# Score products of a head as one 96-row matmul, with k and v products ahead of the attention loop

### Which function is being tuned?

```python
def _L0_xattn_ref(q, k, v, mask, Wq, bq, Wk, bk, Wv, bv, Wo, bo):
    ...
    qh = heads(q, Wq, bq)
    kh = heads(k, Wk, bk)
    vh = heads(v, Wv, bv)
    scores = jnp.einsum('bhqd,bhkd->bhqk', qh, kh) / math.sqrt(DK)
    scores = jnp.where(mask == 0, jnp.float32(-1000000000.0), scores)
    weights = jax.nn.softmax(scores, axis=-1)
    out = jnp.einsum('bhqk,bhkd->bhqd', weights, vh)
    out = out.transpose(0, 2, 1, 3).reshape(b, -1, H * DK)
    return out @ Wo.T + bo
...
x = x + _L0_xattn_ref(_layernorm(x, axis=-1), ctx_1024, ctx_1024, ...)
x = x + _L0_ffn_ref(_layernorm(x, axis=-1), ...)
```

### What was edited?

- Each head's three partial score products become one matmul over 96 rows. Its stationary operand is a stack of q's hi, hi and lo (32 rows each), its moving operand a stack of k's hi, lo and hi, for 128 keys. A unit has four such matmuls of 128 columns, one for each head, in place of three of 512.
- The stacks qs and ks are written by transfers inside SBUF, issued by SyncE: twelve of 32 partitions for each group of four heads, so 48 in a block for q, and 24 in all for k. The block-diagonal key tiles, with the memsets and the partial writes that filled them, are gone.
- Two q groups of the next block (kind next) are computed in each block instead of one (q0), and STEPS is laid out anew.
- All k and v products stand ahead of the first block, with their evictions. The first unit waits for the stack of k group 0 as well.

```diff
 STEPS = {
-    0: [], 1: [("q", 1, 0, 4)], 2: [("q", 2, 0, 1)], 3: [("q", 2, 1, 3)], 4: [("q", 2, 3, 4), ("o", 1, 0, 1)],
-    5: [], 6: [("o", 0, 0, 2), ("o", 1, 1, 2), ("o", 0, 2, 4)], 7: [("q", 3, 0, 2)], 8: [("o", 1, 2, 4)],
-    9: [("q", 3, 2, 4), ("x", 0, 0, 4)], 10: [("x", 1, 0, 4)], 11: [("x", 2, 0, 4), ("x", 3, 0, 4)],
-    12: [("o", 2, 0, 2)],
-    13: [("o", 2, 2, 3), ("q0", 0, 0, 2), ("o", 2, 3, 4), ("q0", 0, 2, 3), ("o", 3, 0, 1), ("q0", 0, 3, 4)],
-    14: [("o", 3, 1, 4)], 15: [],
+    0: [("q", 2, 0, 2)], 1: [("q", 2, 2, 4)], 2: [("q", 3, 0, 2)], 3: [("q", 3, 2, 4)],
+    4: [("o", 0, 0, 2)], 5: [("o", 0, 2, 4)], 6: [("o", 1, 0, 2)], 7: [("o", 1, 2, 4)],
+    8: [("o", 2, 0, 2)], 9: [("o", 2, 2, 4), ("x", 0, 0, 4), ("x", 1, 0, 4)], 10: [("x", 2, 0, 4), ("x", 3, 0, 4)],
+    11: [("o", 3, 0, 1), ("next", 0, 0, 2)], 12: [("next", 0, 2, 4)], 13: [("o", 3, 1, 3)],
+    14: [("o", 3, 3, 4), ("next", 1, 0, 1)], 15: [("next", 1, 1, 4)],
 }
+NEXT = 2
 
 W_SLOTS = {10: 0, 11: 1, 12: 2, 13: 3, 14: 4, 15: 5}
 JOBS = [(slot, kind, which) for slot in range(UNITS) for kind, which, _, end in STEPS[slot] if end == KC]
 
 PV_SLOTS = {3: 3, 7: 0, 11: 1, 15: 2}
 STATS_SLOTS = {0: 0, 1: 1, 2: 2, 3: 3}
-RSTD_SLOT = 5
-APPLY_SLOTS = {6: 0, 7: 1, 8: 2, 9: 3}
-BIAS_SLOTS = {1: 0, 4: 1, 7: 2, 8: 3}
-
-K_SLOTS = {2: 3}
-K_OUT_SLOTS = {0: 2, 2: 3}
-KBD_HI_SLOTS = {1: 2, 3: 3}
-KBD_LOW_SLOTS = {0: 1, 4: 2, 8: 3}
-V_SLOTS = {5: 0, 9: 1}
+RSTD_SLOT = 4
+APPLY_SLOTS = {5: 0, 6: 1, 7: 2, 8: 3}
+BIAS_SLOTS = {1: 0, 3: 1, 5: 2, 7: 3}
+
 WO_SLOTS = {6 + n: n for n in range(2 * KC)}
-N_PRO = TILES + 1
+N_PRO = TILES + NEXT
+STACK = 3 * DK
+COPIES = 16 * 3 * 4
...
+    def stacked(self, c):
+
+        return self.at(2 * COPIES, COPIES * (c // 2 + 1))
...
-        kbd_hi = sb("kbd_hi", [P, B, GROUPS, 4 * KEYS], F32R)
-        kbd_lo = sb("kbd_lo", [P, B, GROUPS, 4 * KEYS], F32R)
+        ks = sb("ks", [STACK, GROUPS, 4, B * KEYS], F32R)
+        qs = sb("qs", [STACK, 2, 4, BLOCK], F32R)
...
+            def stack_k(first, end, sem_):
+
+                sp.wait_ge(k_hi_done, end)
+                for j in range(4):
+                    own = slice(j * DK, (j + 1) * DK)
+                    for part in (0, 2):
+                        sp.dma_start(ks[part * DK:(part + 1) * DK, first:end, j, :].bitcast(F32),
+                                     k_hi[own, first:end, :].bitcast(F32)).then_inc(sem_, 16)
+                sp.wait_ge(k_lo_done, end)
+                for j in range(4):
+                    own = slice(j * DK, (j + 1) * DK)
+                    sp.dma_start(ks[DK:2 * DK, first:end, j, :].bitcast(F32),
+                                 k_lo[own, first:end, :].bitcast(F32)).then_inc(sem_, 16)
+
+            def stack_q(c, hi_no, job, units):
+
+                n = c % 2
+                wait(sp, scored, units)
+                sp.sem_inc(q_free_seen, 1)
+                sp.wait_ge(job_hi, hi_no + 1)
+                for j in range(4):
+                    own = slice(j * DK, (j + 1) * DK)
+                    for part in range(2):
+                        sp.dma_start(qs[part * DK:(part + 1) * DK, n, j, :].bitcast(F32),
+                                     qT_hi[own, n, :].bitcast(F32)).then_inc(in_qs[n], 16)
+                sp.wait_ge(job_out, job + 1)
+                for j in range(4):
+                    own = slice(j * DK, (j + 1) * DK)
+                    sp.dma_start(qs[2 * DK:3 * DK, n, j, :].bitcast(F32),
+                                 qT_lo[own, n, :].bitcast(F32)).then_inc(in_qs[n], 16)
+
+            stack_k(0, 1, in_ks[0])
+            stack_q(0, TILES, TILES, 0)
+            stack_k(1, GROUPS, in_ks[1])
+            stack_q(1, TILES + 1, TILES + 1, 0)
...
+                def stack(kind, c):
+
+                    job, hi_no = next(x[2:4] for x in blk.jobs() if x[:2] == (kind, c))
+                    stack_q(c, hi_no, job, blk.at(UNITS, TILES * (c - 1) + (UNITS if kind == "next" else 0)))
+
+                stack("q", 2)
+                if not blk.first:
+                    store(0)
...
+                stack("q", 3)
                 if not blk.first:
-                    store(0)
                     store(1)
                 for t in range(TILES):
 
@@ -403,8 +440,13 @@
                     residual(1)
                     store(2)
                     residual(2)
+                if not blk.last:
+                    stack("next", 0)
+                if not blk.first:
                     store(3)
                     residual(3)
+                if not blk.last:
+                    stack("next", 1)
...
-                    pe.wait_ge(job_out, blk.q_ready(c))
+                    pe.wait_ge(in_qs[c % 2], blk.stacked(c))
                 tok = slice(t * P, (t + 1) * P)
-                three(S_BANK[u % 2][:, :], qT_hi[:, c % 2, tok], qT_lo[:, c % 2, tok],
-                      kbd_hi[:, blk.batch, c, :], kbd_lo[:, blk.batch, c, :], True, True).then_inc(scored, 1)
+                keys = slice(blk.batch * KEYS, (blk.batch + 1) * KEYS)
+                for j in range(4):
+                    last = pe.matmul(S_BANK[u % 2][:, j * KEYS:(j + 1) * KEYS], qs[:, c % 2, j, tok],
+                                     ks[:, c, j, keys], start=True, stop=True)
+                last.then_inc(scored, 1)
...
             k_product(1)
+            for t in range(TILES):
+                job_steps(t, JOB_BANK[t % 3], t - 2, "x", t, 0, KC, ready=t + 1)
+            k_product(2)
+            k_product(3)
             pe.wait_ge(wq_ready, KC // 2)
             pe.wait_ge(wq_split, KC)
             pe.wait_ge(job_out, TILES)
-            job_steps(TILES, JOB_BANK[TILES % 3], TILES - 2, "q0", 0, 0, KC)
-            k_product(2)
-            pe.wait_ge(k_ready, 2)
+            for c in range(NEXT):
+                job_steps(TILES + c, JOB_BANK[(TILES + c) % 3], TILES + c - 2, "next", c, 0, KC)
+            pe.wait_ge(in_v, 16)
+            v_product(0)
+            pe.wait_ge(k_ready, GROUPS)
+            v_product(1)
+            pe.wait_ge(in_ks[0], COPIES)
 
             def attention(blk):
                 for u in range(UNITS):
-                    if blk.first and u % TILES == 0:
-                        pe.wait_ge(kbd_ready, 4 * (u // TILES + 1))
+                    if blk.first and u == TILES:
+                        pe.wait_ge(in_ks[1], COPIES)
                     scores(blk, u)
...
-                    if blk.first and u in K_SLOTS:
-                        k_product(K_SLOTS[u])
-                    if blk.first and u in V_SLOTS:
-                        if u == min(V_SLOTS):
-                            pe.wait_ge(in_v, 16)
-                        v_product(V_SLOTS[u])
                     if blk.pv(u):
...
-            def q_hi(job, src, c, units):
+            def q_hi(job, src, c, staged):
                 act.wait_ge(job_done, job + 1)
-                wait(act, scored, units)
+                wait(act, in_qs[c % 2], staged)
...
+            def k_high(c):
+                act.wait_ge(k_ready, c + 1)
+                act.activation(k_hi[:, c], k_raw[:, c].rearrange("p b k -> p (b k)"), ACT.Copy).then_inc(k_hi_done, 1)
+
+            k_high(0)
             for t in range(TILES):
                 x_hi(t, JOB_BANK[t % 3], t)
             act.wait_ge(in_wq, 16)
             for k in range(KC // 2):
                 act.activation(wq_hi[:, k, :], wq_raw[:, k, :], ACT.Copy).then_inc(wq_hi_done, 1)
-            act.wait_ge(made, 3)
-            act.wait_ge(k_ready, 1)
-            for j in range(4):
-                act.activation(head(kbd_hi, j, 0), k_head(j, 0), ACT.Copy).then_inc(kbd_first_hi, 1)
+            for c in range(1, GROUPS):
+                k_high(c)
             act.wait_ge(in_cols, 48)
-            q_hi(TILES, JOB_BANK[TILES % 3], 0, 0)
+            for c in range(NEXT):
+                q_hi(TILES + c, JOB_BANK[(TILES + c) % 3], c, 0)
...
-            def kbd_low(c):
-
-                for j in range(4):
-                    if c == 0:
-                        dve.wait_ge(kbd_first_hi, j + 1)
-                    else:
-                        dve.wait_ge(kbd_hi_done, 4 * (c - 1) + j + 1)
-                    dve.tensor_tensor(head(kbd_lo, j, c), k_head(j, c), head(kbd_hi, j, c).bitcast(F32),
-                                      ALU.subtract).then_inc(kbd_ready, 1)
-
-            for t in range(TILES):
-                normalise(t, 1)
+            def k_low(c):
+                dve.wait_ge(k_hi_done, c + 1)
+                dve.tensor_tensor(k_lo[:, c], k_raw[:, c].rearrange("p b k -> p (b k)"), k_hi[:, c].bitcast(F32),
+                                  ALU.subtract).then_inc(k_lo_done, 1)
+
+            normalise(0, 1)
+            normalise(1, 1)
+            k_out(0)
+            normalise(2, 1)
+            k_out(1)
+            normalise(3, 1)
+            k_low(0)
             for t in range(TILES):
                 x_lo(t, JOB_BANK[t % 3], t)
-            k_out(0)
```

(81 more changed lines are left out.)

### What did one profiled run look like?

How to read it: one execution, slowest core, us unless ns; L and a number is a source line. 1 busy time by engine, 2 the same in 40 slices (tenths; PEclk the granted TensorE clock), 3 DMA queues, 4 the chain that set the end, 5 groups by cost and what they waited for, 6 DMA issues and landing times.

```text
span 1131.3 us, 16504 instructions
## 1 busy us (share of the span) xinstructions
PE 1113.0 (98%) x5348; PEld 891.2 (79%) x5348; DVE 567.2 (50%) x1048; ACT 430.9 (38%) x1415; POOL 343.1 (30%) x354
## 2 busy tenths in 40 slices
PE   8999999999999999999999999999999999999998
PEld 7667777777777778888888888888888888888887
DVE  6988888787887843343234224224224224224222
ACT  3798888788788841111111111111111111111110
POOL 5665545455464679912002002002002001000100
PEclk9999999999999999999999999999999999999999
DMA  9012121221214235211002003003003003001000
GB/s 325 12 37 75 55 96 53 90 74 47 84 48 140 94 98 182 75 49 63 1 19 93 0 0 111 0 0 111 0 0 111 0 0 111 0 0 62 14 1 37
DMA packets 46184, 67.00 MB, mean 59 GB/s; under 512 B 4272, under 2 KB 17072, under 8 KB 46128
## 3 DMA queue, kind: packets, MB, share of 16 engines
q1 hardware_dynamic: 45696, 66.34, 17.5%
q10 hardware_dynamic: 432, 0.01, 0.0%
HBM read 49.56 MB, written 16.78 MB: 59 GB/s over the span
## 4 chain that ended last, share of the span: by engine, by line
PE 78%; issue 7%; POOL 6%; DVE 5%; ACT 3%; DMA 0%; POOLq 0%; DVEq 0%; ACTq 0%
PE bank L452 24%; PE bank L454 24%; PE bank L453 24%; POOL pr L951 4%; ACT pr L683 2%; PE bank L495 2%; PE bank L467 2%; PE bank L508 1%; POOL res L942 1%; DVE neg_max L867 1%; DVE sc L860 1%; DVE xn L759 1%; POOL sc L945 0%; DVE stats L749 0%; ACT pT L675 0%
## 5 line engine op out<-in xcount | busy, mean ns | idle before, releaser
L733 ACT ACTIVATE h_raw<-bank,b_col 128x512 f32<-128x512 f32 x128 | 88.3, 691 | 592.7 <-PE bank L454 592.7
L886 DVE CAST h_hi<-h_raw 128x512 fp32r<-128x512 f32 x128 | 63.8, 499 | 456.3 <-ACT h_raw L733 456.3
L683 ACT ACTIVATE pr<-sc,neg_max 128x128 f32<-128x128 f32 x512 | 200.7, 399 | 49.9 <-DVE neg_max L867 49.9
L452 PE MATMUL bank<-w_chunk,h_lo 128*128 128x512 f32 x512 | 200.5, 392 | 0.0
L454 PE MATMUL bank<-w_chunk,h_hi 128*128 128x512 f32 x512 | 199.4, 389 | 0.0
L452 PE MATMUL bank<-xT_hi,w_chunk 128*128 128x512 f32 x512 | 199.4, 389 | 0.0
L454 PE MATMUL bank<-xT_hi,w_chunk 128*128 128x512 f32 x512 | 199.2, 389 | 0.0
L453 PE MATMUL bank<-w_chunk,h_hi 128*128 128x512 f32 x512 | 199.2, 389 | 0.0
L453 PE MATMUL bank<-xT_lo,w_chunk 128*128 128x512 f32 x512 | 199.2, 389 | 0.0
L951 POOL TENSOR_TENSOR pr<-pr,row_inv 128x512 f32<-128x512 f32 x128 | 133.4, 1042 | 174.6 <-DVE row_inv L847 174.3
L942 POOL TENSOR_TENSOR res<-res,b_row 128x512 f32<-128x512 f32 x32 | 45.5, 1453 | 403.8 <-DMA res<-x_between 403.7
(11 more groups left out here) (70 smaller groups left out, 1490.4 us busy)
## 6 DMA issues: line engine op xcount, KB each, us to landing
xn<-in_x SPq DMA_DIRECT2D x32, 256.0 KB, 2.8
res<-in_x SPq DMA_DIRECT2D x32, 256.0 KB, 3.1
x_between<-res SPq DMA_DIRECT2D x32, 256.0 KB, 2.0
xn<-x_between SPq DMA_DIRECT2D x32, 256.0 KB, 2.7
w_stage<-in_w SPq DMA_DIRECT2D x32, 256.0 KB, 3.0
res<-x_between SPq DMA_DIRECT2D x32, 256.0 KB, 3.6
out<-res SPq DMA_DIRECT2D x32, 256.0 KB, 2.1
mask_sb<-in_mask SPq DMA_DIRECT2D x8, 256.0 KB, 3.2
```

Of the source, the lines that this page charges most:

```text
L452: pe.matmul(out_ap, a_lo, b_hi, start=start, stop=False)
L683: last = act.activation(pr[:, t, j, :], sc[:, t, j, :], ACT.Exp, bias=neg_max[:, t, j:j + 1], accum_out=row_sum[:, t, j:j + 1])
L733: act.activation(h_raw[:, m % 2, :], UP_BANK[m % 2][:, :], ACT.Relu, bias=b1_col[:, m:m + 1]).then_inc(relued, 1)
L886: dve.tensor_copy(h_hi[:, m % 2, :], h_raw[:, m % 2, :]).then_inc(hi_done, 1)
```

### What were the times without the change?

| | us |
|---|---|
| median of three executions (1134.33 to 1135.5) | 1134.42 |
| span of the profiled execution | 1131.3 |
| TensorE matmuls busy in it (98%) | 1113.0 |
| TensorE weight loads busy (79%) | 891.2 |
| VectorE busy (50%) | 567.2 |
| ScalarE busy (38%) | 430.9 |
| GpSimd busy (30%) | 343.1 |

### Did it help?

Change in run time: +4.7%.

The changed kernel takes 1187.78 us (median of four, 1186.7 to 1191.65) against 1134.6 us: a ratio of 1.0474, with a 95% interval from 1.0459 to 1.0489. It is 53 us slower. The profiled execution, the longest of the four, took 1191.65 us and has a span of 1189.8 us.

The account below looks back on a forecast made before the run. TensorE was taken to bound the attention part: 1134.4 us, less 17 us for seven blocks at 2.5 us each, plus 3 us net for the prologue, gave 1120 us, between 1103 and 1160.

Parts of the forecast that it names:

- TensorE bounds the attention part: Attention blocks: in about 46 us TensorE is busy for 45.24, ScalarE for 38.87, VectorE for 39.23, so TensorE's savings count.
- A narrow matmul costs 0.11 us: Scores of a unit: four new matmuls take 0.44 us in place of 0.68, saving 0.24 us, 31 us in 128 units.
- A narrow rounded matmul may run at the unrounded rate: Rival, scores: 0.90 instead of 0.68 us a unit, kernel about 1165 us; three chances in ten, late stacks included.
- Late stacks: Q stacks asked for late, after slot 12; counted within the slower rival's three chances in ten, with no time given.
- ScalarE and VectorE let 2.5 of the 3.9 us of a block through: Attention blocks: these two engines, at 39 of 42.4 us, limit the gain to 2.5 us in each of seven, 17 us.
- Waits at block starts are within the 2.5 us: Block starts: waits there are covered by the 2.5 us gain counted for each block, with no term of their own.
- The size of an issue: SyncE's queue: 0.48 us a transfer, so twelve for a group of heads take 5.8 us and 48 in a block 23.
- The prologue costs 3 us net: Ahead of the first block: moved k and v products and the second q group add 3 us net.

### Why was the prediction wrong?

The prediction was 1120 us, faster, with a range of 1103 to 1160; the kernel took 1187.8 against 1134.6 us. The main cause is the building of the stacks by transfers: TensorE stands still until the last of a stack has landed. With the x transposes spread over four slots, and the order of the products so held the same, the kernel took 1194.3 us with the transfers and 1125.2 us with none. The transfers cost 69 us (TensorE waited 64 us for stacks in the first of the two), and without them the kernel is 9 us faster than the one before. The order that the changed kernel has takes 6.5 us less than the spread one.

**TensorE bounds the attention part: right.** When its score products became cheaper and nothing waited for transfers, blocks 2 to 7 went from 48.1 to 45.3 us each, with TensorE busy for 43.1 of the 45.3.

**A narrow matmul costs 0.11 us, so a unit (the scores of four heads for 128 rows) saves 0.24 us: right.** Four took 0.40 us to the next instruction where three wide ones had taken 0.68, and the four transposes behind them 0.37 instead of 0.35: 0.26 us saved. The Trainium skill, in "TensorE: Matmul & The Clock Gate" under "LDWEIGHTS (loading the stationary operand)", gives a weight load its number of columns over 1.2 in ns, so 107 ns for 128 columns by that estimate. The 0.10 us measured for each narrow matmul lies close to it, while a quarter of the 0.23 us of a 512-column one would be 0.06; that the load sets this pace is not shown by a run.

**A narrow rounded matmul may run at the unrounded rate, 0.90 us for a unit: did not happen.** The kernel did end on the slower side, but not by this way. Late stacks were named beside it, without a price.

**ScalarE and VectorE let 2.5 of the 3.9 us of a block through, 17 us in seven blocks: right in size, once nothing waits for transfers.** Without them six blocks were 17 us shorter and the last 1 us. TensorE's busy time in a block fell by 4 us (from 47.1 to 43.1), of which 2.8 came through. What held back the rest were waits for VectorE, 1.5 us in a block for oT_lo and 0.7 for the sum of the output projection; none for ScalarE is among them. The size is in part luck: a stretch of 46 us had been taken for a block, which was 48.1 us long, so TensorE would need 44.2 us after the saving and not 42.4 (46 less 3.9 is 42.1).

**"Waits at block starts are within the 2.5 us": this step failed.** The prediction gave the stacks no term of their own in the sum. It priced one at its issues alone, 5.8 us, with nothing for the landing, and had seen that the first stack of the next block is asked for after slot 12. From the end of slot 12, about 244.3 us in the block shown in the trace, it is 2.3 us to the end of the eviction, 6.9 us for eleven issues and 2.0 us from the start of the twelfth to its landing: 11.2 us, against 8.6 us of other work that TensorE had. By the prediction's own price it is 2.3 and 5.8, 8.1 us, and nothing would have waited; so the step failed by the lead time, 9.0 us from eviction to stack where it had 5.8. TensorE stood still for the other 2.6 us at each block start, and for 5.8 and 4.2 us at two points of the first block. In the whole trace it waited 36 us for stacks. Taking the loop's transfers away alone gave 25 us (1187.8 to 1162.7). Doubling the number of issues at the same bytes cost 194 us, so the price is that of the issues. The Trainium skill, in "DMA: Bandwidth & Descriptors" under "Rules for kernel authors", says to coalesce many small transfers into a large one, since under 64 KB one pays mostly overhead. The runs agree: a transfer of 32 KB held the queue for 0.63 us and one of 64 KB for 0.62, and both landed 2.0 us after their issue.

**The size of an issue: 0.62 us, not 0.48.** The rate was read from four loads of 256 KB from HBM and taken for copies inside SBUF of 32 partitions. It was also at the low end for such loads: another four in the same prologue took 0.60 us each, and in the changed kernel the ones that had taken 0.48 took 0.57.

**The new order of products: left out of the sum.** It puts two x transposes (of the next rows) into each of two slots, where TensorE then waits 2.0 us for VectorE's sum of the output projection and 1.8 us for its xT_lo in each block. With no q transfers in the loop, one x transpose in each of four slots took the time from 1162.7 to 1132.5 us, 30 us. With the transfers in, the same step cost 6.5 us: the bunched order loses time of its own, and it shortens the wait for the stack at a block start by a little more, from 7.2 to 2.6 us.

**The prologue costs 3 us net: the term was too small.** The first unit started 14.5 us later and the first block, which should have been shorter, was 13.3 us longer, 28 us together. Without any transfer and with the x transposes spread the first unit started 9.7 us later and the block was 3.7 us shorter, 6 us net. Of the 22 us between, 7.5 went from the block with the loop's transfers and 2.5 with the spreading of the x transposes; the prologue's 48 transfers took 2.4 us of the start and 6.9 of the block. Their issues held SyncE's queue for 31 us, until 52 us. The last 2.5 us, at the start, stood only in the profiled execution of the changed kernel, the longest of its four. The k and v products were not moved alone, so their own share is not shown.

**The clock, not in the prediction.** It was 0.50, the lower of the two levels (1.2 of 2.4 GHz), between 56 and 68 us, after TensorE had stood still for 5.8 us. Blocks 2 and 7 had a mean clock of 0.88 and 0.89 and took 55 us, where those between, at 1.00, took 51.4. With transposes in the waits block 2 ran at 1.00 and took 51.2 us, 4 less, but the first block took 3 us more at a higher clock than before, and blocks 3 and 4 took 1 and 2 us more. The mean clock rose from 0.970 to 0.984 and the time was 1189.2 us. So the low clock follows from the waits and costs 4 us in a block such as the second; its cost over the whole kernel stays open.

### What carries over to other kernels?

Price an operand that is built by transfers by its lead time, from the eviction to the landing of the last piece, and lay that along the schedule to the first instruction that reads it; a count of busy shares does not show it (four stacks took 30 of the 51 us of a block in SyncE's queue, and TensorE waited all the same). Count issues, not bytes, and take the price of one from a transfer of the same kind. When a change lays out the schedule anew, read each slot for a bank that its reader frees only a slot later: here that was worth 30 us, but with the transfers in place the same step cost 6.5 us. No run issued the stacks from a second engine's queue or in fewer transfers, so how much of the lead time can be saved is not shown.

### What did the runs show of the hardware?

A transfer of 64 KB between SBUF partitions held SyncE's queue for 0.62 us (eight in 4.94), no less than one of 256 KB from HBM (four in 1.93 and four in 2.40 in the kernel before, 0.48 and 0.60 each); halves of 32 KB cost as much each (sixteen in 10.01, 0.63). From the start of an issue to the landing it was 2.0 us for both sizes. Eight small matmuls in a row, four rounded ones over 96 rows and four transposes, took 0.77 us, 0.10 each (0.40 us for the first kind and 0.37 for the second), at a clock of 1.00. The granted clock fell to 0.50 after TensorE had stood still for 5.8 or 7.8 us, and to a mean of 0.70 over 4 us behind two waits of about 2 us in one block, where in the changed kernel almost the same two waits (2.05 and 1.82 us) left it at 1.00.
